# One tile in sixty-four is loaded row by row by SyncE's queue

**Trace summary.** One profiled execution on the slowest core, in us unless ns is written; L12 is line 12 of the kernel. 1 busy time (PEld: TensorE's weight loads), 2 busy tenths in 40 slices (PEclk: granted clock), 3 DMA queues, 4 the chain that ended last, 5 costly groups with the idle time before them and its releaser, 6 DMA issues. The chain is left out here.

```text
span 2698.7 us, 64223 instructions
## 1 busy us (share of the span) xinstructions
PE 2090.3 (77%) x16928; PEld 1594.7 (59%) x16929; DVE 1701.2 (63%) x5311; ACT 970.7 (36%) x3028; POOL 1694.6 (63%) x1794
## 2 busy tenths in 40 slices
PE   5557778787778887888888888888888646998980
PEld 4445556555556665566666666666666435887870
DVE  5545556566666766676777777777777754542343
ACT  3423223333333333333334334444444433533430
POOL 1167777777777777777777777777777171241145
PEclk9878888888888988999999999999999758999995
DMA  4674433333333333333333343343333233343354
GB/s 155 184 185 109 109 108 108 108 108 109 108 108 108 108 109 109 109 108 108 108 109 109 108 108 108 108 109 109 109 108 105 72 113 119 102 137 116 115 186 140
DMA packets 163328, 314.22 MB, mean 116 GB/s; under 512 B 41760, under 2 KB 89598, under 8 KB 163200
## 3 DMA queue, kind: packets, MB, share of 16 engines
q0 software_dynamic: 84960, 235.58, 31.6%
q1 hardware_dynamic: 66560, 73.55, 8.5%
q10 hardware_dynamic: 11712, 4.01, 0.6%
HBM read 264.41 MB, written 50.19 MB: 117 GB/s over the span
## 5 line engine op out<-in xcount | busy, mean ns | idle before, releaser
L691 POOL DMA_INDIRECT arena<-node_rows,column_data x1568 | 1486.9, 948 | 576.3 <-issue 476.0
L1045 PE MATMUL bank<-arena 128*128 128x260 f32 x3904 | 1054.8, 418 | 1.0 <-DVE arena L1423 1.0
L1045 PEld LDWEIGHTS bank<-arena 128*128 128x128 f32 x3904 | 780.4, 209 | 202.2 <-DVE arena L1423 84.8
L1423 DVE SCALAR_TENSOR_TENSOR arena<-bank,arena 128x512 f32<-128x512 f32 x976 | 664.8, 685 | 0.4 <-issue 0.4
L1390 DVE TENSOR_TENSOR_SCAN scan_ring<-flag_ring,bank 32x128 f32<-32x128 f32 x244 | 99.5, 408 | 475.7 <-PE bank L1093 459.3
L1378 DVE TENSOR_TENSOR arena<-bank,col_ring 128x512 f32<-128x512 f32 x488 | 326.0, 668 | 16.1 <-ACT col_ring L805 16.1
L854 ACT ACTIVATE arena<-bank 128x1024 bf16<-128x1024 bf16 x244 | 249.9, 1024 | 220.8 <-PE bank L1067 220.8
L847 ACT ACTIVATE acc<-acc,keep x976 | 260.6, 338 | 188.6 <-DVE acc L1458 126.5
L1067 PE MATMUL bank<-ident_b,arena 128*128 128x128 bf16 x1952 | 210.9, 237 | 88.5 <-DVE arena L1378 84.7
L818 ACT ACTIVATE score_ring<-arena 128x32 f32 x244 | 63.0, 258 | 583.9 <-SPq L581 475.6
L718 POOL DMA_INDIRECT slot_rows<-arena x98 | 105.5, 1076 | 183.9 <-DVE arena L1557 155.8
(11 more groups left out here) (229 smaller groups left out, 1956.4 us busy)
## 6 DMA issues: line engine op xcount, KB each, us to landing
arena<-node_rows,column_data POOLq DMA_INDIRECT x1568
arena<-slot_rows SPq DMA_DIRECT2D x59, 256.0 KB, 2.8
expert_rows<-arena SPq DMA_DIRECT2D x59, 256.0 KB
node_rows<-acc SPq DMA_DIRECT2D x7, 910.0 KB, 10.4
arena<-in_x SPq DMA_DIRECT2D x7, 768.0 KB, 4.7
column_data<-in_x SPq DMA_DIRECT2D x7, 768.0 KB, 5.1
out_dram<-acc SPq DMA_DIRECT2D x7, 768.0 KB
ew<-in_L_ffn_expert_w SPq DMA_DIRECT2D x18, 256.0 KB
```

The costliest lines, as they stand in the source:

```text
L691: pool.indirect_dma_start(raw(g % SLOTS)[:, j * ROW:(j + 1) * ROW], None, node_rows, bass.IndirectOffsetOnAxis(ap=idx_tab[:, g * TILES + j ...
L1045: last = pe.matmul(bank[6 + v % 2][:, 0:ROW], onehot32(v)[:, j * P:(j + 1) * P], weighted(v)[:, j * ROW:(j + 1) * ROW], start=(j == 0), st ...
L1423: dve.scalar_tensor_tensor(parts[:, q, 0:HEAD_DIM], weight[:, q, :].to_broadcast([P, 2 * HEADS, HEAD_DIM]), CAP, rows[:, q, 0:HEAD_DIM], A ...
```

**Old kernel.**

- measured, median of 3 runs: 2693.95 us (2690.97 to 2697.66)
- the profiled execution: 2700.43 us, span 2698.7 us
- granted TensorE clock, mean: 0.892
- TensorE matmul busy: 2090.3 us (77%)
- VectorE busy: 1701.2 us (63%)
- GpSimd busy: 1694.6 us (63%)
- ScalarE busy: 970.7 us (36%)
- DMA queue of GpSimd's gathers: 84960 packets, 31.6% of 16 engines
- DMA queue of SyncE and ScalarE: 66560 packets, 8.5% of 16 engines

**Reference program.**

```python
# x: (6250, 256); src, dst: (200000,), sorted by dst; 4 heads of 64
def gat(x, edge_index, W, att_src, att_dst, bias):
    h = (x @ W).reshape(N, HEADS, HEAD_DIM)
    alpha_s, alpha_d = (einsum('nhc,hc->nh', h, a) for a in (att_src, att_dst))
    e = leaky_relu(alpha_s[src] + alpha_d[dst], 0.2)
    ex = exp(e - segment_max(e, dst)[dst])
    alpha = ex / (segment_sum(ex, dst)[dst] + EPS)
    return segment_sum(h[src] * alpha[:, :, None], dst).reshape(N, 256) + bias

x = x + gat(layernorm(x), ...)
x = x + moe(layernorm(x), ...)     # router, softmax, top 2 of 6, three layers per expert
```

**Patch.** Of the groups 9, 17, 25, ... 193 (24 in all) GpSimd gathers only seven tiles. The source numbers of the eighth tile are loaded into one partition of SBUF; in the turn of eight groups before, SyncE reads each number into a register and starts a DMA of that one row into a buffer, ten before and ten after each relay's wait for landed rows (16 in the first turn). When the slot comes free a DMA moves the 128 rows from the buffer into the slot, and the relay of that group waits for it as well. SyncE's loop now goes over turns of eight groups rather than four.

```diff
@@ -22,6 +22,10 @@
 SLOTS = 4
 FILL = 2
 STEPS = NG + NW - 1
+
+
+TURN = 8
+ALONE = [g for g in range(TURN, NG) if g % TURN == 1]
 CHUNKS = 2
 assert STEPS <= CHUNKS * P and NG <= CHUNKS * P
 
@@ -352,6 +356,8 @@
         zexp = sb("zexp", 2 * Q)
         score_ring = sb("score_ring", 3 * Q)
         lists = sb("lists", 4 * LIST, i32, parts=1)
+        lone_rows = sb("lone_rows", ROW)
+        lone_src = sb("lone_src", P, i32, parts=1)
 
         def raw(slot):
             return arena[:, raw_at + slot * RAW:raw_at + (slot + 1) * RAW]
@@ -480,6 +486,8 @@
         src_rows_in, src_rows_set, idx_ps, idx_set = sem("src_rows_in"), sem("src_rows_set"), sem("idx_ps"), sem("idx_set")
         landed, slot_free = sem("landed"), sem("slot_free")
         rows_in = sems("rows_in", SLOTS)
+        lone_src_in, lone_rows_in = sem("lone_src_in"), sem("lone_rows_in")
+        lone_moved = sem("lone_moved")
         flags_in = sems("flags_in", UNROLL)
         (cols_set, onehot_set, oht_ps, oht_set, score_ps, scanned, scan_ps, seg_set, px_ps,
          scores_set, top_set, tope_set, lr_set, newmax_set, rise_set, rise_cut, keep_set, ex_ps, zsum_set, zlr_set,
@@ -569,31 +577,70 @@
             sp.dma_start(lists[0:1, :], step_lists.unsqueeze(0)).then_inc(windows_in, 16)
             sp.wait_ge(windows_in, 16)
 
-            def relay(it, u, frees=True):
-
-                i = it * SLOTS + u
+            def load_lone_src(it):
+                sp.dma_start(lone_src[0:1, :], src_pad[bass.ds(it * TURN + (TURN + 2), 1), (TILES - 1) * P:TILES * P]).then_inc(lone_src_in, 16)
+
+            def load_lone_rows(it, u, part):
+
+                first = 4 if type(it) is int else 1
+                per = -(-P // (2 * (TURN - first)))
+                n0 = (2 * (u - first) + part) * per
+                if u < first or n0 >= P:
+                    return
+                if u == first and part == 0:
+                    sp.wait_ge(lone_src_in, it * 16 + 16)
+                    if type(it) is not int:
+                        sp.wait_ge(lone_moved, it * 16)
+                    sp.nop(nofuse=True)
+                for n in range(n0, min(n0 + per, P)):
+                    row = sp.value_load(lone_src[0:1, n:n + 1], min_val=0, max_val=N_NODES - 1)
+                    sp.dma_start(lone_rows[n:n + 1, :], node_rows[bass.ds(row, 1), :]).then_inc(lone_rows_in, 16)
+
+            def move_lone_rows(it):
+
+                sp.wait_ge(lone_rows_in, it * (16 * P))
+                sp.nop(nofuse=True)
+                sp.dma_start(raw(1)[:, (TILES - 1) * ROW:TILES * ROW], lone_rows[:, :]).then_inc(lone_moved, 16)
+
+            def relay(it, u, frees=True, alone=True):
+
+                i = it * TURN + u
                 if frees:
                     n = sp.value_load(lists[0:1, bass.ds(3 * LIST + i - (SLOTS - 2), 1)], min_val=4, max_val=4 * LIST * 256)
                     sp.wait_ge(msg_set, n)
                     sp.nop(nofuse=True)
                     sp.sem_inc(slot_free, 1)
-                sp.wait_ge(rows_in[u], it * (16 * TILES) + 16 * TILES)
+                if u == 0 and frees and not (type(it) is int and it == 0):
+                    move_lone_rows(it)
+                if alone:
+                    load_lone_rows(it, u, 0)
+                a_turn = TURN // SLOTS * TILES - (1 if u % SLOTS == 1 else 0)
+                sp.wait_ge(rows_in[u % SLOTS], it * (16 * a_turn) + (u // SLOTS + 1) * 16 * TILES)
+                if u == 1 and type(it) is int and it > 0:
+                    sp.wait_ge(lone_moved, it * 16)
                 sp.nop(nofuse=True)
                 sp.sem_inc(landed, 1)
+                if alone:
+                    load_lone_rows(it, u, 1)
+                    if u == 0:
+                        load_lone_src(it)
 
             for u in range(SLOTS):
-                relay(0, u, u == SLOTS - 1)
+                relay(0, u, u == SLOTS - 1, alone=False)
+            load_lone_src(0)
             sp.wait_ge(flags_out, 16 * CHUNKS * HEADS)
             sp.wait_ge(col_copied, 4 * CHUNKS)
             for w, d in ((ew1, e_w1), (ew2, e_w2), (ew3, e_w3)):
                 for e in range(EXPERTS):
                     sp.dma_start(w[:, e * 512:(e + 1) * 512].rearrange("p (k n) -> p k n", k=2),
                                  d[e, :, :].rearrange("(k p) n -> p k n", p=P)).then_inc(weights_in, 16)
-            with sp.Fori(1, NG // SLOTS - 1) as it:
-                for u in range(SLOTS):
+            for u in range(SLOTS, TURN):
+                relay(0, u)
+            with sp.Fori(1, NG // TURN) as it:
+                for u in range(TURN):
                     relay(it, u)
             for u in range(SLOTS):
-                relay(NG // SLOTS - 1, u, u < SLOTS - 1)
+                relay(NG // TURN, u, u < SLOTS - 1, alone=False)
 
             sp.wait_ge(cols_set, STEPS)
             for b in range(WAVES[0][1] + 2):
@@ -687,7 +734,7 @@
             for g in range(NG):
                 if g >= SLOTS:
                     pool.wait_ge(slot_free, g - SLOTS + 1)
-                for j in range(TILES):
+                for j in range(TILES - 1 if g in ALONE else TILES):
                     pool.indirect_dma_start(raw(g % SLOTS)[:, j * ROW:(j + 1) * ROW], None, node_rows,
                                             bass.IndirectOffsetOnAxis(ap=idx_tab[:, g * TILES + j:g * TILES + j + 1], axis=0)
                                             ).then_inc(rows_in[g % SLOTS], 16)
```

**Effect.** Change in run time: +83.0%.

The kernel after takes 4926.06 us (median, 4918.42 to 4942.46), against 2692.82 us before: ratio 1.8296, 95% interval 1.8241 to 1.8352. It lies in the forecast range (3,800 to 5,050 us), 376 us above the forecast of 4,550 us. The profiled execution has a span of 4940.7 us.

What follows compares the result with a forecast made beforehand. SyncE was to replace GpSimd as bound: 147 us of row loads plus 8 and 4 us, near 159 us a turn, 79 us more than before, times 24, 1,890 us; less small savings about 4,550 us, range 3,800 to 5,050 us.

Steps and rivals of the forecast that it cites:

- SyncE becomes the bound either way: SyncE's queue, edge stage: 128 row loads take 108 us at 0.84 us or 164 us at 1.28 us, against 80 us of gathers.
- One row load takes about 1.15 us: SyncE's queue: register load, arithmetic and DMA issue per row, estimated between 0.84 and 1.28 us; 147 us a turn.
- Eight relays 8 us, landing and move 4 us: Rest of SyncE's turn beside the row loads: 8 us for relays, 4 us for last rows' landing and move.
- small savings: Whole kernel: an unitemised deduction after adding 1,890 us, giving about 4,550 us.
- 24 gathers are worth 30 us if nothing else moves: GpSimd, edge stage: 24 gathers taken off the path at 1.25 us each save 30 us.
- The way in which it could have been no slower: SyncE: row load under 0.55 us, fast one-row issue, overlapped register load; fits in waiting, 2,664 us; faster 4%, within 0.3% 1%.

**Why the prediction was right, and which term was too small.**

**The main cause.** The change loads 3,072 rows one by one from SyncE's queue, which is the same queue that frees slots and announces landed rows. Each row takes 1.24 us of that queue, and a turn of eight groups has 128 of them, so it takes 172.4 us where GpSimd's gathers needed 80 us, and everything waits for SyncE. Its wait for landed rows fell from 1636.1 to 21.1 us. With neither the register loads nor the one-row DMAs, and the 24 gathers still gone, the kernel took 2673.65 us; with both it took 4926.06 us.

**"SyncE becomes the bound either way" held.** It was argued from the pieces of a load and a DMA, a pattern that the expert stage of the kernel before has twelve times: 128 x 0.84 us = 108 us is already more than 80 us. With half of the rows loaded one by one the kernel took 3076.06 us and a turn 94.9 us, still SyncE's, and the cost was 402 us instead of half of 2,252 us, as it must be where mainly what is over the gathers' time counts.

**"One row load takes about 1.15 us" was the term that was too small.** It took 1.24 us between neighbouring rows, with 128 rows a turn and with 64. Six micro-operations sum to 0.98 us and gaps make up the rest. Over 3,072 rows this is some 276 us of the 376 us by which the forecast was short. The 1.15 us had no row behind it: it lay between 0.84 us, a sum of pieces without their gaps, and 1.28 us, the period of six such loads and DMAs in the kernel before. That period was nearly right. The sum of pieces had also taken 0.27 us for every register load, the median of twelve, while four of the six loads with the period of 1.28 us were slower (kernel before, line 610: four loads of the first six, then the second six):

```profile
L610 SPq TENSOR_LOAD <-arena x4: 459/493/527, 2231.3 to 2235.2; - x4
L610 SPq TENSOR_LOAD <-arena x6: 267/268/275, 2448.8 to 2454.3; - x6
```

So the slow load stood in the kernel before, and the median hid it.

**"Eight relays 8 us, landing and move 4 us" was nearly right.** The rest of a turn measured 172.4 - 128 x 1.24 = 13.7 us, not 12 us, some 41 us in all. A few rows take longer than 1.24 us, so the split between rows and rest is rough. Further the forecast took some 34 us off as small savings (2,694 + 1,890 = 4,584 us), though no gather that is saved shows in the time once SyncE is the bound. Some 25 us of the 376 us stay unexplained.

**"24 gathers are worth 30 us if nothing else moves" was a little high and did not matter.** With one DMA of neighbouring rows in place of the row loads the kernel was 23 us faster than before (ratio 0.9919, 0.9892 to 0.9947); that is the gathers less whatever the move and the longer turn cost. With SyncE overloaded the gathers are worth nothing that shows: with all 1,568 gathers back and the row loads kept the kernel took 4926.52 us, 0.5 us from the kernel with the change.

**The way in which it could have been no slower did not come about, but half of it was real.** It said that one-row DMAs might issue far faster than large ones. They do issue faster: 0.225 us against the 0.33 us of a 256 KB DMA, and one such DMA follows another in 0.32 us. With one register load for 8 to 16 DMAs the kernel took 2686.75 us, slightly faster than before (ratio 0.9965, 0.9954 to 0.9976). What it needed besides was that the register load overlaps the DMA, and it does the opposite: right behind a one-row DMA the load takes 0.49 us instead of 0.27 us. With five loads ahead of five DMAs the kernel took 4266.78 us instead of 4926.06 us. With the loads alone, and one DMA a turn instead of 128, the kernel took 2892.3 us. So the register loads (0.58 us a row by themselves) are a larger part than the DMA issues (0.32 to 0.42 us), and the rest of the 1.24 us comes from their alternation.

**What to carry to other kernels.**

A queue that looks idle because it stands in waits has only the time of those waits to give: take the period of the new work start to start from the same pattern in the trace, not from the sum of its pieces, multiply it by the count, and compare a whole turn with the turn of the present bound before counting any gain. Work put into a queue that also carries semaphores for others delays all of them once that sum is over; here the limit was near (79.4 - 13.7) / 1.24 = 53 rows a turn (worked out, not run), where 79.4 us is the turn with no row loads. The two ways of fetching rows are far apart: one gather of 128 rows takes 1.25 us of GpSimd, as much as a single row takes of SyncE. If rows must be addressed one by one, load several row numbers into registers first and then issue their DMAs; here that took the kernel from 4926.06 to 4266.78 us, still 1.58 times the kernel before.

**What the hardware showed that was not expected.**

- **A register load can be slower behind a DMA issue.** On SyncE it took 0.49 us when it alternated with one-row DMAs, 0.27 us when loads stood alone, and mostly so in runs of five, where the first of a run, directly behind a one-row DMA, was still slow (0.53 us in one such run). Only the order was changed, and the kernel went from 4926.06 to 4266.78 us. It is not so behind every DMA: directly behind a DMA of 128 rows no load took over 0.29 us, and in the kernel before, where loads alternate with 256 KB DMAs, four of twelve took 0.46 to 0.53 us and eight 0.26 to 0.28 us. Why the load waits, and when, was not tried and stays open.
- **A load and its arithmetic have a period of 0.58 us** though their three pieces sum to 0.43 us. The Trainium skill, page "DMA: Bandwidth & Descriptors", section "Latency and other measured facts", puts the floor of a `tensor_load` at about 600 ns. This case's trace agrees if the whole period of 0.58 us is meant; the load instruction alone took 0.27 us, which is under that floor.
- **Starting a DMA is not free for the engine that starts it.** A one-row DMA occupied the queue for 0.225 us and followed the last one after 0.32 us, or 0.42 us where each had its own row number. The same page, section "Issuing engines are not separate DMA queues", says that the time to initiate a DMA is usually small relative to the DMA itself. The move of 128 rows agrees, with 0.50 us in the queue and 2.0 us to its landing. But initiating adds up in one queue: 128 one-row DMAs at 0.42 us would hold it for 53 us of a turn, and with their register loads in between they held it for 159 us.
- **TensorE's granted clock fell with its waiting.** In the edge stage it was 0.91 before and 0.67 after, a mean of stretches at 1.2 and at 2.4 GHz; TensorE's matmuls were busy for 82% of that stage before and 46% after. One matmul of line 1092 took 487 ns instead of 418 ns. No cost of it shows, since TensorE waited over 2,100 us for the scores.

```profile
185.00:2110.00 1925.00, 1572.70 (x14311) 1169.61 (x14312) 1336.48 (x4299) 710.07 (x2390) 1446.88 (x1526) 0.91 0.40 109
350.00:4315.00 3965.00, 1837.78 (x13743) 1338.68 (x13744) 1286.98 (x4124) 681.38 (x2294) 1368.49 (x1450) 0.67 0.19 52
```

The lines are the edge stage before and one stretch of it after: bounds and length in us, busy time and instructions of TensorE's matmuls and weight loads, VectorE, ScalarE and GpSimd, then the granted clock, the DMA share and GB/s.
